# First attention of a fused transformer block: 64-row score tiles, f32 weights, 32-column weighing tiles

**Profile.** How to read it: one execution, slowest core, us unless ns; L and a number is a source line. 1 busy time by engine, 2 the same in 40 slices (tenths; PEclk the granted TensorE clock), 3 DMA queues, 4 the chain that set the end, 5 groups by cost and what they waited for, 6 DMA issues and landing times.

```text
span 264.2 us, 4574 instructions; the slowest of 8 cores (259.3 to 264.2 us)
## 1 busy us (share of the span) xinstructions
PE 214.9 (81%) x1748; PEld 121.2 (46%) x1748; DVE 187.3 (71%) x308; ACT 160.1 (61%) x267; POOL 103.0 (39%) x91
## 2 busy tenths in 40 slices
PE   1476796896899956969858898897968989999995
PEld 1344454665565423434335543343547544444441
DVE  5566879988699799576976887789896576234231
ACT  2559779975878932454654987597646863233220
POOL 2326735886338672331770530028933600000000
PEclk9999656557599995999968999999989999999999
DMA  6930422420044502830645380337444000100001
GB/s 126 285 84 2 160 83 79 161 81 2 0 161 159 161 0 38 309 134 0 231 138 189 84 307 8 97 107 258 175 174 147 2 1 2 40 0 2 0 0 40
DMA packets 9357, 26.63 MB, mean 101 GB/s; under 512 B 2406, under 2 KB 2662, under 8 KB 9336
## 3 DMA queue, kind: packets, MB, share of 16 engines
q1 hardware_dynamic: 8904, 26.31, 30.5%
q10 hardware_dynamic: 432, 0.04, 0.1%
HBM read 25.82 MB, written 0.52 MB: 100 GB/s over the span
## 4 chain that ended last, share of the span: by engine, by line
PE 43%; DVE 29%; ACT 16%; issue 6%; POOL 2%; DMA 2%; SPq 0%; ACTq 0%; DVEq 0%; POOLq 0%
PE pM L1333 18%; PE pO L1333 8%; DVE qst L816 5%; DVE w_big L783 4%; ACT w_big L482 4%; DVE acc L931 3%; ACT p L531 3%; PE pM L1323 3%; PE pT L1239 3%; ACT p_hi L528 3%; PE pT L1354 2%; PE pR L1251 2%; PE pM L1344 2%; DMA x<-in_x 2%; DVE bn L766 2%
## 5 line engine op out<-in xcount | busy, mean ns | idle before, releaser
L1333 PE MATMUL pM<-w_big,hid 128*128 128x512 f16 x360 | 91.2, 399 | 0.9 <-ACT y L564 0.4
L408 POOL TENSOR_TENSOR p_lo<-p,p_hi 128x512 f16<-128x512 f32 x44 | 56.2, 1288 | 47.5 <-ACT p L531 47.3
L1333 PEld LDWEIGHTS pM<-w_big,hid 128*128 128x128 f16 x360 | 34.5, 102 | 38.9 <-issue 5.9
L783 DVE SCALAR_TENSOR_TENSOR w_big<-stage,w_big 128x1024 f16<-128x1024 f32 x27 | 39.3, 1469 | 2.4 <-ACT w_big L482 2.2
L1239 PE MATMUL pT<-ident,qst 128*128 128x128 f16 x128 | 18.5, 259 | 23.8 <-DVE qT L800 9.6
L482 ACT ACTIVATE w_big<-stage 128x1024 f16<-128x1024 f32 x32 | 33.4, 1066 | 2.6 <-DMA stage<-in_weights 2.6
L528 ACT ACTIVATE p_hi<-pK 128x512 f16<-128x512 f32 x44 | 27.0, 614 | 11.0 <-PE pK L1278 4.9
L816 DVE TENSOR_REDUCE qst<-pR 128x2 f16<-128x512 f32 (+1 forms) x48 | 29.2, 645 | 6.3 <-PE pR L1259 3.5
L531 ACT ACTIVATE p<-pK 128x512 f32<-128x512 f32 x44 | 27.2, 619 | 0.0
L396 POOL TENSOR_TENSOR stage<-stage,wscale 128x1024 f32<-128x1024 f32 x8 | 16.8, 2100 | 23.4 <-ACT w_out L482 9.7
L1239 PEld LDWEIGHTS pT<-ident,qst 128*128 128x128 f16 x128 | 10.0, 109 | 34.6 <-DVE qst L816 16.3
(11 more groups left out here) (163 smaller groups left out, 377.3 us busy)
## 6 DMA issues: line engine op xcount, KB each, us to landing
stage<-in_weights SPq DMA_DIRECT2D x47, 512.0 KB, 3.9
x<-in_x SPq DMA_DIRECT2D x2, 256.0 KB, 5.4
out<-x SPq DMA_DIRECT2D x2, 256.0 KB, 2.0
sel<-in_sel SPq DMA_DIRECT2D x1, 320.0 KB, 9.5
ctx<-in_ctx SPq DMA_DIRECT2D x1, 128.0 KB, 2.7
ident<-in_ident ACTq DMA_DIRECT2D x1, 32.0 KB, 2.8
big_ident<-in_big_ident SPq DMA_DIRECT2D x1, 32.0 KB, 7.9
mask_row<-in_mask_row SPq DMA_DIRECT2D x1, 32.0 KB, 7.5
```

The lines of the kernel that those rows point to most:

```text
L408: pool.tensor_tensor(p_lo[:, u % P_SLOTS], p32[:, u % RAW_SLOTS], p_hi[:, u % P_SLOTS], ALU.subtract).then_inc(plo_ok, 1)
L783: dve.scalar_tensor_tensor(weight_half(n, 1), stage[:, n % W_SLOTS], W_SCALE, weight_half(n, 0), ALU.mult, ALU.subtract).then_inc(w_ok[n % ...
L1333: ins = pe.matmul(to[:, 0:w.shape[-1]], cols[:, p, k, :], w[:, q, k, :], start=(first and k == 0 and i == 0), stop=(last and k == KC - 1 a ...
```

**Timings so far.**

- time, median of 3 runs: 275.85 us (274.9 to 276.59)
- the profiled execution, span of its slowest core: 264.2 us (cores: 259.3 to 264.2)
- PE / PEld busy: 214.9 us (81%) / 121.2 us (46%)
- DVE busy: 187.3 us (71%)
- ACT busy: 160.1 us (61%)
- POOL busy: 103.0 us (39%)

**Task.**

```python
x = x + jnp.tanh(g_xattn[0]) * _L0_xattn_ref(_layernorm(x), ctx_512, ctx_512)
x = x + jnp.tanh(g_ffn[0]) * _L0_ffn_ref(_layernorm(x), ...)            # router, 8 experts, top 2, out
x = x + jnp.tanh(g_xattn[1]) * _L1_xattn_ref(_layernorm(x), ctx_512, ...)  # causal, 16 heads of 32
x = x + jnp.tanh(g_ffn[1]) * _L1_ffn_ref(_layernorm(x), ...)            # gated FFN, 2048 inner

def _L0_xattn_ref(q, k, v):   # 32 query heads of 16, 8 key heads; keys = values = ctx (256 x 128)
    ...
    scores = jnp.einsum('bkgsd,bktd->bkgst', qh, kh) * scale
    attn = jax.nn.softmax(scores, axis=-1) / DROPOUT
    out = jnp.einsum('bkgst,bktd->bkgsd', attn, vh)
```

**Change tried.** Key tiles of the two query rows of a pair are stacked in one transpose: each takes 64 of the 128 partitions, so a score product contracts 48 or 50 rows instead of 112 or 128, and the products of the two halves name different rows of the array and different banks. A `pK` bank holds both key chunks of two heads; one exponential writes f32 weights. The values are f32, 32 columns wide (16 values, a one, zeros), and are the stationary side: four heads write four 32-partition stripes of `pO`. The output lies turned; after four units ScalarE copies `pO` to SBUF and TensorE turns it back in f32, and VectorE divides and adds 16 heads at a time.

```diff
-EXTRA0 = R0 + 3 * D0
+EXTRA0 = 3 * D0
-V0 = D0 + 1
+ROWS0, ROWS1 = EXTRA0 + EXTRAS, 3 * 32 + EXTRAS
+V0 = 32
+GROUP0 = 4
...
     def exps(n, c):
-                act.activation(p_hi[:, u % P_SLOTS], pK[u % 2][:, :], ACT.Exp, scale=scale)
...
+                if n < UNITS0:
+                    if u >= P0_SLOTS:
+                        act.wait_ge(o_done, UNIT_OF[u - P0_SLOTS] + 1)
+                    act.activation(p0[:, u % P0_SLOTS], pK[u % 2][:, :], ACT.Exp,
+                                   scale=D0 ** -0.5 / (Q0_SCALE * K0_SCALE)).then_inc(exp_done, 1)
+                    return
...
+            def o0_out(k):
+                act.wait_ge(o_done, GROUP0 * (k + 1))
...
+                act.activation(o0T[:, :, :], pO[:, :].rearrange("p (n q) -> p n q", q=P), ACT.Copy).then_inc(o0_ok, 1)
...
             for i in range(STEPS0):          # GpSimd
-                if i < UNITS0:
-                    weights_low(i)
...
+            def add_attention0(k):           # VectorE, every four units
...
+                dve.reciprocal(rec[:, 0:heads], o[:, :, D0]).then_inc(rec_ok, 1)
+                dve.wait_ge(rec_ok, k + 1)
+                dve.scalar_tensor_tensor(inc0[:, :, :], o[:, :, 0:D0], tanh_g[:, 0:1],
+                                         rec[:, 0:heads].unsqueeze(2).to_broadcast([P, heads, D0]), ALU.mult, ALU.mult
+                                         ).then_inc(m_out[M_AT["o0", k] % 2], 1)
...
+                dve.tensor_tensor(xb, xb, inc0[:, :, :].rearrange("p h d -> p (h d)"), ALU.add).then_inc(x0_ok, 1)
...
             for i in range(STEPS0):          # VectorE
-                if 2 <= i <= UNITS0:
-                    o_out(i - 2)
...
-            def scores_by_row(n, r):
+            def scores_by_row(n):
...
                 if n < UNITS0:
+                    if n >= 1:
+                        pe.wait_ge(max_ok, 2 * n)
                     g = n % KV0
                     for j in range(2):
-                        ins = pe.matmul(pR[r][:, j, :], qT1[0:EXTRA0, n % 2, j, :], kT0[0:EXTRA0, r, g, :],
-                                        start=True, stop=True)
+                        for r in range(2):
+                            half = slice(R0 * r, R0 * r + EXTRA0)
+                            ins = pe.matmul(pR[r][:, j, :], qT1[half, n % 2, j, :], kT0[half, g, :], start=True, stop=True)
+                            if j == 1:
+                                ins.then_inc(r_done, 1)
...
+            def scores_by_key0(n):
+
+                turn_read(pe, ("q2", n))
+                if n >= 1:
+                    pe.wait_ge(exp_done, 2 * n)
+                for c in range(ST):
+                    for r in range(2):
+                        half = slice(R0 * r, R0 * r + ROWS0)
+                        ins = pe.matmul(pK[r][:, c * S:(c + 1) * S], kT0[half, n % KV0, c * P:(c + 1) * P],
+                                        qT2[half, n % 2, 0:2].rearrange("p j q -> p (j q)"), start=True, stop=True)
+                        if c == ST - 1:
+                            ins.then_inc(k_done, 1)
...
+            def weigh0(n):
+
+                k, at = divmod(n, GROUP0)
+                pe.wait_ge(exp_done, 2 * n + 2)
...
+                for c in range(ST):
+                    for h in range(HEADS):
+                        weights = p0[:, (2 * n + h % 2) % P0_SLOTS, (2 * c + h // 2) * P:(2 * c + h // 2 + 1) * P]
+                        ins = pe.matmul(pO[V0 * h:V0 * (h + 1), at * P:(at + 1) * P], vst0[:, c, n % KV0, :], weights,
+                                        start=(c == 0), stop=(c == ST - 1))
+                ins.then_inc(o_done, 1)
+
+            def turn_outputs0(k):
...
+                for n in range(GROUP0):
+                    ins = pe.transpose(to[:, n * P:(n + 1) * P], o0T[:, n, :], ident32[:, :])
+                ins.then_inc(m_done, 1)
...
             for i in range(STEPS0):          # TensorE
+                if i in (6, 10, 14):
+                    turn_outputs0(i // GROUP0 - 1)
                 if i < UNITS0:
-                    scores_by_key(i, 0)
+                    scores_by_key0(i)
+                if 2 <= i < UNITS0:
+                    weigh0(i - 2)
                 if i + 1 < UNITS0:
                     q_turn("q2", i + 1)
                 if i + 2 < UNITS0:
...
-                    scores_by_row(i + 2, 0)
+                    scores_by_row(i + 2)
```

More of the change, by code:

```diff
@@ L64 @@
 RAW_SLOTS = 3
+P0_SLOTS = 8
 BIAS_OUT, BIAS_ROUTER, BIAS_ROWS, BIAS_LOW = 8, 9, 10, 32
@@ L77 @@
 W_AT = {name: n for n, name in enumerate(WEIGHTS)}
-M_ORDER = ([("keys0", 1), ("keys0", 2), ("keys0", 3), ("ctx",), ("k", 0), ("k", 1), ("v", 0), ("v", 1)]
-           + [("keys1", 0), ("route", 0)] + sum(([("expert", 0, e), ("keys1", e + 1)] for e in range(G1 - 1)), [])
-           + [("expert", 0, e) for e in range(G1 - 1, NE)]
+M_ORDER = ([("keys0", 1), ("ctx",), ("k", 0), ("k", 1), ("v", 0), ("v", 1), ("o0", 0), ("o0", 1)]
+           + [("keys1", 0), ("route", 0), ("expert", 0, 0), ("keys1", 1), ("o0", 2), ("expert", 0, 1), ("keys1", 2),
+              ("expert", 0, 2), ("keys1", 3), ("expert", 0, 3), ("o0", 3)]
+           + [("expert", 0, e) for e in range(G1, NE)]
            + [("route", 1), ("expert", 1, 0), ("mix", 0), ("expert", 1, 1), ("expert", 1, 2), ("q", 0)]
@@ L187, in build @@
     kT1 = sb("kT1", [P, H1, S], F16)
+    with ExitStack() as early:
+        p0 = sb("p0", [P, P0_SLOTS, E], F32, early)
     p_hi, p_lo = sb("p_hi", [P, P_SLOTS, E], F16), sb("p_lo", [P, P_SLOTS, E], F16)
@@ L203, in build @@
     with ExitStack() as early:
-        kst0 = sb("kst0", [P, ST, KV0, 2, P], F16, early)
-        kT0 = sb("kT0", [P, 2, KV0, S], F16, early)
-        oall0 = sb("oall0", [P, ST, H0, V0], F32, early)
+        kst0 = sb("kst0", [P, ST, KV0, 2, R0], F16, early)
+        kT0 = sb("kT0", [P, KV0, S], F16, early)
+        vst0 = sb("vst0", [P, ST, KV0, V0], F32, early)
+        o0T = sb("o0T", [P, GROUP0, P], F32, early)
+        inc0 = sb("inc0", [P, GROUP0 * HEADS, D0], F32, early)
     with ExitStack() as early:
@@ L250, in build @@
     k_done, exp_done, plo_ok = sem("k_done"), sem("exp_done"), sem("plo_ok")
-    o_done, o_ok = sem("o_done"), sem("o_ok")
-    rec0_ok, rec_ok, inc_ok, x0_ok = sem("rec0_ok"), sem("rec_ok"), sem("inc_ok"), sem("x0_ok")
-    kst1_zero, kst1_const, kst1_hi, kst1_dup = (sem(n) for n in ("kst1_zero", "kst1_const", "kst1_hi", "kst1_dup"))
+    o_done, o0_ok, o_ok = sem("o_done"), sem("o0_ok"), sem("o_ok")
+    ident32_in = sem("ident32_in")
+    rec_ok, x0_ok = sem("rec_ok"), sem("x0_ok")
+    kst1_const, kst1_hi, kst1_dup = (sem(n) for n in ("kst1_const", "kst1_hi", "kst1_dup"))
     vst1_const, vst1_hi = sem("vst1_const"), sem("vst1_hi")
-    q1_zero, q1_const, q1_hi, q1_dup = (sem(n) for n in ("q1_zero", "q1_const", "q1_hi", "q1_dup"))
+    q1_const, q1_hi, q1_dup = (sem(n) for n in ("q1_const", "q1_hi", "q1_dup"))
     rows_hi, rows_lo = sem("rows_hi"), sem("rows_lo")
@@ L337, in weight_free @@
         if name == ("down", 2):
-            engine.wait_ge(x0_ok, ST)
+            engine.wait_ge(x0_ok, UNITS0 // GROUP0)
         if name == ("down", 3):
@@ L427, in _ @@
                 deviation(k)
[L428 to L433, removed]
+            pool.memset(vst0[:, :, :, D0:D0 + 1], 1.0)
+            pool.memset(vst0[:, :, :, D0 + 1:], 0.0)
+            pool.wait_ge(ctx_in, 16)
+            pool.tensor_copy(vst0[:, :, :, 0:D0], ctx[:, :, :].rearrange("p c (g d) -> p c g d", d=D0)).then_inc(vst0_ok, 1)
             pool.memset(bias_raw, 0.0).then_inc(bias_zero, 1)
@@ L506, in keys0_out @@
             def keys0_out(k):
[L507 to L508 removed]
+                dst = kT0[:, 4 * k:4 * k + 4, :]
                 if k == 0:
@@ L524, in exps @@
                 act.wait_ge(k_done, u + 1)
-                if u >= P_SLOTS:
-                    act.wait_ge(o_done, UNIT_OF[u - P_SLOTS] + 1)
-                scale = (D0 ** -0.5 / (Q0_SCALE * K0_SCALE) if n < UNITS0 else D1 ** -0.5 / (Q1_SCALE * K1_SCALE))
+                if n < UNITS0:
[4 more added lines that the diff above has]
+                    return
+                first = chunk(UNITS0, 0)
+                act.wait_ge(o_done, max(UNITS0, UNIT_OF[u - P_SLOTS] + 1))
+                scale = D1 ** -0.5 / (Q1_SCALE * K1_SCALE)
                 act.activation(p_hi[:, u % P_SLOTS], pK[u % 2][:, :], ACT.Exp, scale=scale)
-                if u >= RAW_SLOTS:
-                    act.wait_ge(plo_ok, u - RAW_SLOTS + 1)
+                if u - RAW_SLOTS >= first:
+                    act.wait_ge(plo_ok, u - RAW_SLOTS - first + 1)
                 act.activation(p32[:, u % RAW_SLOTS], pK[u % 2][:, :], ACT.Exp, scale=scale).then_inc(exp_done, 1)
@@ L622, in _ @@
             q0_high(0)
-            for k in range(4):
+            for k in range(2):
                 keys0_out(k)
@@ L632, in _ @@
                     exps(i, 1)
+                if i in (5, 9, 13, UNITS0):
+                    o0_out(min(i // GROUP0 - 1, 3))
```

(86 more changed lines are left out.)

117 lines of the change are left out of this document (29 added, 88 removed).

**Effect.** The kernel now needs 5.3% less time.

| | before | changed |
|---|---|---|
| first timing, median | 275.38 us (4 runs, 274.77 to 276.59) | 261.17 us (4 runs, 259.77 to 262.49) |
| ratio of the first timing | | 0.947 (95% interval 0.940 to 0.954) |
| timed again, side by side | 264.86 us (8 runs, 263.97 to 266.97) | 261.61 us (4 runs, 260.63 to 261.99) |
| ratio timed again | | 0.986 (0.982 to 0.991) |
| traced execution, slowest core | 264.2 us | 258.7 us (its own time 261.08) |

A forecast was written before the change was run, and what follows sets the result against it. It took a VectorE-TensorE loop of 3.2 us a unit in the first attention as the bound, four engines nearly full. Gains of 5 us in the middle, 4 early and 2 at the end made 11, giving 265 us (255 to 277).

The forecast's parts named there:

- GpSimd was not the limit by itself.: First attention: GpSimd, busy 8.19 of 10 us, only gated the weighing and stretched VectorE work by its traffic.
- The score products abreast: First attention, TensorE: 64-row products two abreast cut row and key scores from four pairs to two, 0.86 us a unit.
- The weighing: First attention, TensorE, named the risk: eight f32 products 1.7 us in turn, 0.4 four abreast, twice that if f32 streams slower.
- 0.4 us off 3.2, to 2.8: Middle of the first attention: loop 2.5 us at best; with VectorE's other work, 0.4 us a unit expected.
- 4 early and 5 in the middle: First attention: 4 us gained in early steps where ScalarE ended the waits, 5 us in all in the middle.
- The end of the stage: End of the first attention: 2 us gained, a shorter division and addition outweighing the new copy and turns.
- the new copy and turns: End of the first attention: extra output work, outweighed by a shorter division and addition, leaving 2 us gained.
- the low clock of before, 0.54: Middle of the first attention: the clock is low there, 0.54, with TensorE busy 9.29 of 10 us.
- Later stages simply start earlier.: Stages after the first attention: they only start earlier, so 11 us gained in all.
- The strongest way to the other side: Weighing's four column tiles in turn, 3.4 us a unit; TensorE needs 4.7, time near 290 us; slower overall 0.16.
- the 3.4 of the prediction: Weighing on TensorE: us a unit at the low clock if four column tiles run one after another, 0.43 each.

**Why the prediction was right about the direction and where its sum failed.**

The forecast was 265 us (255 to 277), 11 us gained, faster with a chance of 0.74. The first timing gave 261.2 us against 275.4; timed again side by side, 261.6 against 264.9. The direction held, and the absolute time too, that partly by luck: the sum was taken from 275.85 us, and its result of 265 us is what the unchanged kernel took in all later runs. The 11 us did not hold: the traces give 4.2 us (median core 256.3 against 260.5), the second timing 3.3 us, and the 14.2 us of the first timing rest on runs of before 10 us slower than all its later ones, for which no trace gives a cause.

**Main cause.** It is the work taken from ScalarE and GpSimd: the second exponential of every bank (19.8 us) and the subtraction that made the low part (40.7 us). With these two alone taken out of the kernel before, and every TensorE product kept, it took 258.8 us against 265.4. That is as much as the whole change gains, or more. With only the subtraction gone it took 262.7 against 264.9. The granted clock of the stage rose as well when the two were taken out (0.94 instead of 0.54 from 50 to 60 us), but in before itself cores at 0.56 and at 0.70 between units 8 and 15 took 27.4 and 27.3 us, so the clock is not what gave the 24.4 us there.

**"GpSimd was not the limit by itself."** Too strong. Removing its subtraction alone, with both exponentials kept, gained 1.1%, and the traces have the gain between units 8 and 15 (24.7 us instead of 27.3). The prediction had named both ways in which GpSimd could matter, the weighing that waits for it and its traffic with VectorE, but gave them no term. The traffic is seen in the addition of the first attention's first half: on VectorE it took 1.24 us in before, beside the subtraction, and 0.68 with the subtraction gone.

```profile
59.38 1.24 DVE L844 TENSOR_TENSOR x<-x,oall 128x512 f32<-128x512 f32 x1
```

```profile
55.55 0.68 DVE L846 TENSOR_TENSOR x<-x,oall 128x512 f32<-128x512 f32 x1
```

On three cores of before it fell between two subtractions and took 0.67. The second addition, beside a GpSimd weight split in both kernels, took 2.5 us in both. The Trainium skill, "SBUF — State Buffer", section "Who interferes with whom", says that a VectorE operation with two SBUF inputs and a GpSimd operation that reads SBUF exclude each other on a shared port pair. The traces of this case agree, with 0.68 us alone and 1.24 and 2.5 us beside GpSimd.

**The score products abreast.** Right as a mechanism: four products of 64-row tiles took 0.54 us (start to the next instruction) at the low clock instead of 0.85, and forced into turn, in the changed kernel, they took 0.96 and cost it 7.8 us (269.4 against 261.6). But the forecast counted their saving as gain. By an estimate from the measured times it went into the rest of the new forms: with the score products in turn the changed kernel took 10.6 us longer than the kernel before without second exponential and subtraction (269.4 against 258.8), which does as well with the old products and the old weighing. What each new form costs of that was not measured alone.

**The weighing.** This is the first of two steps that failed in the sum: it was priced at 0.4 us four abreast, or twice that, and left out of the loop. It measured 1.01 us a unit at the low clock, against 0.63 for the 24 old products in the chain of before:

```profile
55.17 0.63 PE pO L1307 x24
```

It stood in a loop: key products 0.61, weighing 1.01, turn 0.34, copy 0.28, exponential 0.60, with signals 3.0 us a unit. The forecast was 0.4 us off 3.2, to 2.8. Units 0 to 15 gave 3.5 us in all (58.1 to 54.6) where 9 were forecast, 4 early and 5 in the middle: 2.5 up to unit 8 and 1.0 from there (27.3 to 26.3), where 0.4 for each of seven units would be 2.8. The end of the stage gave 2.1 us where 2 were forecast. With the weighing put behind the turn and the row products, a unit of the middle took 2.75 us instead of 3.0, but the kernel only 0.9 us less, within the noise, so the weighing in the loop is not all of it.

**The output groups.** The forecast let the new copy and turns be outweighed at the end. They come after every four units, and two of them fall into the middle. At one, ScalarE's copy of the bank, 0.50 us, and four f32 turns, 1.08, stand bare between an exponential and the next key products, and the step from unit 11 to 12 took 4.5 us where its neighbours took 3.0. At the other, the division and addition of the group on VectorE, 1.10 us, stand in the chain of waits ahead of a maximum, and the step from 7 to 8 took 5.0. The kernel before without second exponential and subtraction took 2.9 and 4.0 us for the two steps. That is 2.6 us less, and it is 1.8 us ahead at unit 15 (65.6 against 67.4). No run moved this work, so that it costs this is read from the traces.

**The clock.** The forecast kept the low clock of before, 0.54. The slowest core of the changed kernel ran at 0.50 from 50 to 70 us, and the kernel is sensitive to it: in its first trace, between units 8 and 15, seven cores at 0.50 to 0.55 took 26.2 to 26.4 us, and the one that had 0.67 from 50 to 60 us took 25.7. In the kernel with the weighing put later, two cores at 0.66 took 24.7 us there and four at 0.50 to 0.54 took 25.5.

**"Later stages simply start earlier."** Missed by 1.9 us in one trace and 3.6 in the other. From the end of the attention to the end of the kernel before takes 168.2 us and the changed kernel 170.1 (171.8 in its second trace). The first place is visible: TensorE stood 2.46 us for an expert's output that ScalarE could take from its bank only after two weight splits, and one of those had waited for its transfer. The chain there begins with that transfer:

```profile
97.12 6.67 DMA stage<-in_weights
103.79 0.02 issue
103.81 0.02 ACT w_out L443
```

And the wait on TensorE's side, from the timeline:

```profile
105.41 0.82 PE L1317 MATMUL pM<-w_big,hid 128*128 128x512 f16 x3 [2.46 <-ACT y L536]
```

The chain of the second trace holds the same transfer, which ends at 103.3 us, and so does that of the kernel before without second exponential and subtraction (103.2 us), which gave back 1.9 us as well; the chain of before holds no transfer between 84 and 120 us. That the weights then bind the stage was read from these traces, and no run tested it.

**The strongest way to the other side**, weighing tiles in turn at 290 us, did not come. The tiles run abreast: sixteen passes took 1.01 us at the low clock, where eight f16 products of as many columns took 0.85 in turn, so that sixteen would take 1.7. Widened to 128 columns, so that they can't run abreast, the passes took 1.86 us instead of 0.57 at the full clock, and 3.49 in the one unit that still ran at the slow rate, as the 3.4 of the prediction had it. Even that kernel took 269.8 us and not 290; its granted clock was 1.00 from 50 to 60 us and that of the changed kernel 0.50. The Trainium skill, "TensorEngine Tiling (Array Packing)", section "Key Properties", says that different tiles can load weights and multiply in parallel; the 3.3 times measured here between wide products and four column tiles agrees, with weight loads four times as wide in it.

**What to carry to other kernels.**

When several engines are nearly full, test the removal of one engine's work alone before rebuilding the others: here leaving out two small instructions a bank gave all that a new layout of the products gave. When a product becomes dearer, look at which instructions queue behind it on its own engine, for here 0.4 us more of weighing delayed a turn that the next exponential needed, and look for work that comes once every few rounds, like the output turns, since the round that holds it is not seen in the trace of its neighbours. Take a side-by-side timing again before explaining a gain that the two traces don't show.

**What the runs showed of the hardware that was not expected.**

- The granted clock of the stage rose with an edit that made the work dearer. From 50 to 60 us the changed kernel was busy on TensorE 8.96 of 10 us, at 0.50 (1.2 GHz); with its weighing products 128 columns wide TensorE was busy 8.18 us, at 1.00 (2.4 GHz), and the clock was 1.00 in every ten microseconds from 30 to 80. A price taken at one level did not hold for the edited kernel.
- An f32 product of 128 x 128 with 128 columns streamed shows as two passes, together 0.23 us at the full clock (1.86 us for eight); four column tiles abreast brought eight products to 0.57 us. At half the clock they took 1.01, not quite twice.
- Four 256-column products on two row halves took 0.54 us at the low clock, against 0.85 us for four of 112 rows: 1.6 times, not 2. Against the same four on one half, 0.96 us, it is 1.8 times.
- The profile's clock row can be wrong at the start: it read 1.00 from 20 to 30 us, while f32 passes at 22.5 us took 3.49 us in one kernel and at 25.2 us 1.01 in another, against 1.86 and 0.57 later at 1.00.
